# Relational layer: transfers tile by tile, more buffers for one-hots, passes of 15 steps, semaphore waits in place of a drain

### What is the reference?

```python
def _rgcn(x, edge_index, edge_type, weight, root, bias):
    src, dst = (edge_index[0], edge_index[1])
    msgs = x[src]
    out = x @ root + bias
    n = x.shape[0]
    for r in range(weight.shape[0]):
        mask = (edge_type == r).astype(x.dtype)
        sums = jax.ops.segment_sum(msgs * mask[:, None], dst, num_segments=n)
        cnt = jax.ops.segment_sum(mask, dst, num_segments=n)
        mean = sums / jnp.maximum(cnt, 1.0)[:, None]
        out = out + mean @ weight[r]
    return out
u = _rgcn(x, edge_index, edge_type, weight, root, bias)
z = jnp.concatenate([u, x], axis=1) @ w_gate + b_gate
h = jnp.tanh(u) * z + x * (1.0 - z)
```

### What was edited?

X is copied to memory one tile per step (steps 10 to 19) and the bias put in one tile per step (steps 30 to 39), in place of all of X ahead of the first weights and all of the bias at step 20. The ring of end one-hots has 4 places for 2, the start one-hots 8 for 4. A pass of the counts takes 15 steps (12 edge tiles in each of 14) for 16, so that the steps 75 to 79 count nothing. In the right half an addition into U waits by semaphore until the addition before it is done, in place of a drain of VectorE, and a root addition is followed by a drain.

```diff
@@ -2127,20 +2127,20 @@
 
             LEFT = range(0, NR * T)
             with ExitStack() as s3:
-                WIDE, PASSES, PER_PASS, OCTETS, RING = 2 * R, T // 2, NR * T // (T // 2), NT // 8, 2
+                WIDE, PASSES, PER_PASS, OCTETS, RING = 2 * R, T // 2, 15, NT // 8, 4
                 sb3 = lambda n, s, d=F32: s3.enter_context(nc.sbuf_tensor(f"pairs_{n}", s, d))
                 sem3 = lambda n, **k: semaphore(nc, s3, f"pairs_{n}", **k)
                 nodes, zeros = sb3("nodes", [SLOT, N], F16), sb3("zeros", [SLOT, R], BF16)
-                ends, starts = sb3("ends", [SLOT, RING, 8, R], BF16), sb3("starts", [SLOT, PACK, WIDE], BF16)
+                ends, starts = sb3("ends", [SLOT, RING, 8, R], BF16), sb3("starts", [SLOT, 8, WIDE], BF16)
                 counts = sb3("counts", [R, 2, T, R])
                 pair_ps = s3.enter_context(nc.psum_tensor("pairs_ps", [R, T, 256], F32))
                 numbered, zeroed, taken = sem3("numbered"), sem3("zeroed"), sem3("taken")
                 counts_out, c_fetched = sem3("counts_out", pool_dma=True), sem3("c_fetched", pool_dma=True)
                 ends_in = lanes(nc, s3, "pairs_ends_in", RING, pool_dma=True)
-                built, counted = lanes(nc, s3, "pairs_built", PACK), lanes(nc, s3, "pairs_counted", PACK)
-                shares = [12] * 3 + [11] * 12 + [0]
+                built, counted = lanes(nc, s3, "pairs_built", 8), lanes(nc, s3, "pairs_counted", 8)
+                shares = [12] * 14 + [0]
                 first = [sum(shares[:n]) for n in range(PER_PASS + 1)]
-                assert first[-1] == NT and len(shares) == PER_PASS
+                assert first[-1] == NT and len(shares) == PER_PASS and PASSES * PER_PASS < NR * T
                 with nc.Block() as block:
                     @block.gpsimd
                     def _(pool):
@@ -2154,7 +2154,7 @@
 
                         for e in range(PASSES * OCTETS):
                             if e >= RING:
-                                pool.wait_ge(counted[PACK - 1], 2 * (e - RING + 1))
+                                pool.wait_ge(counted[7], e - RING + 1)
                             o = e % OCTETS
                             pool.dma_start(ends[:, e % RING, :, :].rearrange("p j s -> p (j s)"),
                                            K.hot_table[:, 8 * o * R:8 * (o + 1) * R]).then_inc(ends_in[e % RING], 16)
@@ -2170,16 +2170,16 @@
 
                     @block.sync
                     def _(sp):
-                        sp.dma_start(kept[:, D:2 * D].rearrange("(t p) d -> p t d", p=R), K.X[:, :, :]).then_inc(x_kept, 16)
                         for q in range(W, KC):
                             load(sp, q)
                         load_for(sp, 2)
                         for n in LEFT:
                             load_for(sp, n + 3)
-                            if n == 2 * T:
-                                sp.wait_ge(x_kept, 16)
-                                for t in range(T):
-                                    sp.dma_start(U[:, t, :], I["L1_gnn_bias"].unsqueeze(0).broadcast_to([R, D])).then_inc(bias_in, 16)
+                            if T <= n < 2 * T:
+                                sp.dma_start(kept_rows(n % T, D, 2 * D), K.X[:, n % T, :]).then_inc(x_kept, 16)
+                            if 3 * T <= n < 4 * T:
+                                sp.wait_ge(x_kept, 16 * T)
+                                sp.dma_start(U[:, n % T, :], I["L1_gnn_bias"].unsqueeze(0).broadcast_to([R, D])).then_inc(bias_in, 16)
                             store(sp, n)
                         for u in range(2):
                             sp.wait_ge(stored[u], 16 * NR * T // 2)
@@ -2193,9 +2193,9 @@
                             empty(act, n)
                             high(act, n + 2)
                             p = n // PER_PASS
-                            if n % PER_PASS == PER_PASS - 2:
-                                for u in range(PACK):
-                                    act.wait_ge(counted[u], (p + 1) * NT // PACK)
+                            if p < PASSES and n % PER_PASS == PER_PASS - 2:
+                                for u in range(8):
+                                    act.wait_ge(counted[u], (p + 1) * OCTETS)
                                 if p:
                                     act.wait_ge(counts_out, 16 * p)
                                 act.activation(counts[:, :, :, :], pair_ps[:, :, 0:WIDE].rearrange("p b (a s) -> p a b s", a=2), ACT.Copy
@@ -2204,21 +2204,21 @@
                     @block.tensor
                     def _(pe):
                         def count(p, j):
-                            e, f, u = p * OCTETS + j // 8, p * NT // PACK + j // PACK, j % PACK
-                            if u == 0:
+                            e, u = p * OCTETS + j // 8, j % 8
+                            if j % PACK == 0:
                                 count.packed = pe.value_load(K.dst_tile[0:1, j // PACK:j // PACK + 1])
                             b = nc.s_assert_within((count.packed >> (4 * (j % PACK))) & 15, 0, T - 1, skip_runtime_bounds_check_because=
                                                    "sort_edges clamps each packed number to the node tiles there are")
-                            pe.wait_ge(built[u], f + 1)
-                            if j % 8 == 0:
+                            pe.wait_ge(built[u], e + 1)
+                            if u == 0:
                                 pe.wait_ge(ends_in[e % RING], 16 * (e // RING + 1))
-                            pe.matmul(pair_ps[:, ds(b, 1), 0:WIDE].rearrange("p a c -> p (a c)"), ends[:, e % RING, j % 8, :], starts[:, u, :],
+                            pe.matmul(pair_ps[:, ds(b, 1), 0:WIDE].rearrange("p a c -> p (a c)"), ends[:, e % RING, u, :], starts[:, u, :],
                                       start=False, stop=False, skip_group_check=True).then_inc(counted[u], 1)
 
                         pe.wait_ge(zeroed, 1)
                         for n in LEFT:
                             p, i = n // PER_PASS, n % PER_PASS
-                            if i == 0:
+                            if i == 0 and p < PASSES:
                                 if p:
                                     pe.wait_ge(taken, p)
                                 for k in range(T // 2):
@@ -2226,16 +2226,16 @@
                                               K.ident4b[:, :, :].rearrange("p a c -> p (a c)"), start=True, stop=False, skip_group_check=True)
 
                             def between(m):
-                                if m % 2 and m // 2 < shares[i]:
+                                if m % 2 and p < PASSES and m // 2 < shares[i]:
                                     count(p, first[i] + m // 2)
                             product(pe, n, between)
 
                     @block.vector
                     def _(dve):
                         def mark(p, j):
-                            f, u = p * NT // PACK + j // PACK, j % PACK
-                            if f:
-                                dve.wait_ge(counted[u], f)
+                            e, u = p * OCTETS + j // 8, j % 8
+                            if e:
+                                dve.wait_ge(counted[u], e)
                             dve.tensor_scalar(starts[:, u, :], nodes[:, p * WIDE:(p + 1) * WIDE], rec[:, j, SRCF:SRCF + 1],
                                               None, ALU.is_equal).then_inc(built[u], 1)
 
@@ -2245,8 +2245,9 @@
                         dve.wait_ge(numbered, 1)
                         for n in LEFT:
                             low(dve, n)
-                            for j in range(shares[n % PER_PASS]):
-                                mark(n // PER_PASS, first[n % PER_PASS] + j)
+                            if n < PASSES * PER_PASS:
+                                for j in range(shares[n % PER_PASS]):
+                                    mark(n // PER_PASS, first[n % PER_PASS] + j)
                             split_for(dve, n)
 
             with ExitStack() as s3:
@@ -2342,7 +2343,8 @@
                             b = nc.s_assert_within((absorb.packed >> (4 * (j % PACK))) & 15, 0, T - 1, skip_runtime_bounds_check_because=
                                                    "sort_edges clamps each packed number to the node tiles there are")
                             a = flat(U[:, ds(b, 1), v * HD:(v + 1) * HD])
-                            dve.drain()
+                            if s:
+                                dve.wait_ge(absorbed, s)
                             dve.wait_ge(summed, s + 1)
                             dve.tensor_tensor(a, a, ps_sum[s % BANKS][:, :], ALU.add).then_inc(absorbed, 1)
 
@@ -2351,6 +2353,7 @@
                             dve.drain()
                             dve.wait_ge(multiplied, n + 1)
                             dve.tensor_tensor(a, a, ps[n % 2][:, :], ALU.add).then_inc(copied[n % 2], 1)
+                            dve.drain()
 
```

### What does the profiler show before the change?

The page is one execution under the profiler, slowest core; times in us unless marked ns, Lnnn a source line. Parts: engine busy times, 40 slices in busy tenths (PEclk is TensorE's granted clock), DMA queues, the critical chain, the costliest instruction groups (busy, mean ns, idle before and its releaser), DMA issues. The chain is left out here.

```text
span 5013.3 us, 52963 instructions
## 1 busy us (share of the span) xinstructions
PE 3468.8 (69%) x15494; PEld 2430.0 (48%) x15494; DVE 2867.6 (57%) x4872; ACT 1361.4 (27%) x2236; POOL 1340.9 (27%) x1371
## 2 busy tenths in 40 slices
PE   1417767440497889899998889588615788844883
PEld 1216656220364666677775554346613432344772
DVE  4039965758564555577778865735575237433542
ACT  1012200243121222466666770112111100012431
POOL 4746657000043441232224430000000027202101
PEclk8759875665798999999999999798856899956996
DMA  2037724100233333455544541110200137216663
GB/s 73 3 91 192 172 75 134 34 0 4 75 115 118 108 108 116 131 160 152 156 139 136 147 146 77 39 42 32 54 4 8 45 96 199 69 41 166 217 221 126
DMA packets 223988, 504.13 MB, mean 101 GB/s; under 512 B 58520, under 2 KB 72408, under 8 KB 222385
## 3 DMA queue, kind: packets, MB, share of 16 engines
q0 software_dynamic: 105936, 250.80, 18.9%
q1 hardware_dynamic: 117825, 250.46, 15.2%
HBM read 407.79 MB, written 93.12 MB: 100 GB/s over the span
## 5 line engine op out<-in xcount | busy, mean ns | idle before, releaser
L2123 PE MATMUL l_ps<-l_w_high,l_left_high 128*125 128x512 f32 x1600 | 662.7, 414 | 122.3 <-DVE l_left_low L2091 122.0
L2123 PE MATMUL l_ps<-l_w_low,l_left_high 128*125 128x512 f32 x1600 | 662.6, 414 | 0.0
L2123 PE MATMUL l_ps<-l_w_high,l_left_low 128*125 128x512 f32 x1600 | 661.7, 414 | 0.0
L2278 POOL DMA_INDIRECT l1s_g<-Y,by_dst x336 | 326.3, 971 | 605.9 <-DVE l1s_g_low L2334 549.9
L2123 PEld LDWEIGHTS l_ps<-l_w_high,l_left_high 128*125 128x125 f32 x1600 | 301.9, 189 | 218.9 <-issue 151.7
L2239 DVE TENSOR_SCALAR pairs_starts<-pairs_nodes,by_dst 128x250 bf16<-128x250 f16 x840 | 230.8, 296 | 248.2 <-PE pairs_ps L2215 245.1
L2123 PEld LDWEIGHTS l_ps<-l_w_low,l_left_high 128*125 128x125 f32 x1600 | 302.2, 189 | 72.8 <-issue 2.0
L2123 PEld LDWEIGHTS l_ps<-l_w_high,l_left_low 128*125 128x125 f32 x1600 | 302.6, 189 | 71.2 <-issue 1.6
L2083 ACT ACTIVATE l_out<-l_ps 125x512 f32<-125x512 f32 x180 | 107.1, 595 | 764.3 <-PE l_ps L2123 725.6
L2347 DVE TENSOR_TENSOR X<-X,l1s_ps 125x512 f32 x336 | 231.1, 688 | 135.9 <-issue 127.7
L2091 DVE TENSOR_TENSOR l_left_low<-l_XT,l_left_high 128x1000 fp32r<-128x1000 f32 x200 | 239.2, 1196 | 121.1 <-ACT l_left_high L2087 94.2
(11 more groups left out here) (676 smaller groups left out, 7661.4 us busy)
## 6 DMA issues: line engine op xcount, KB each, us to landing
f_w<-in_L_ffn_w_dram SPq DMA_DIRECT2D x24, 2048.0 KB, 8.3
Y<-l_out SPq DMA_DIRECT2D x160, 250.0 KB
l_w<-in_L_gnn_weight_dram SPq DMA_DIRECT2D x128, 256.0 KB, 5.3
pairs_ends<-hot_table POOLq DMA_DIRECT2D x105, 250.0 KB, 3.4
f_results<-f_y SPq DMA_DIRECT2D x24, 500.0 KB
X<-in_x_dram SPq DMA_DIRECT2D x2, 5000.0 KB
l_gate_rows_in<-l_kept SPq DMA_DIRECT2D x10, 1000.0 KB
pair_count<-pairs_counts POOLq DMA_DIRECT2D x5, 1220.7 KB
```

The lines of the kernel that those rows point to most:

```text
L2123: last = pe.matmul(ps[u][:, :], a, b, start=m == 0, stop=m == len(todo) - 1)
L2278: pool.indirect_dma_start(g[:, s % GR, :], None, Y[v], bass.IndirectOffsetOnAxis(ap=K.by_dst[:, j, YROW:YROW + 1], axis=0)).then_inc(gathe ...
```

### How fast was the old version?

| | us |
|---|---|
| time, median of 3 runs | 5006.04 (5002.89 to 5014.45) |
| the profiled execution | 5015.4 |
| its span in the trace | 5013.3 |
| TensorE busy | 3468.8 (69%) |
| VectorE busy | 2867.6 (57%) |
| ScalarE busy | 1361.4 (27%) |
| GpSimd busy | 1340.9 (27%) |

### Faster or slower?

Faster: a run takes 3.9% less time than it did.

The changed kernel takes 4816.55 us (median of 4 runs, 4807.91 to 4818.03); the kernel before, run beside it, 5009.49 us. The ratio is 0.9612, 95% interval 0.9595 to 0.9629: 193 us faster. The profiled execution has a span of 4816.2 us for 5013.3 before.

A forecast was written before the change was run, and what follows sets the result against it. TensorE's products and counting matmuls pace the left half, with holes; VectorE the right half's last 40 steps. Savings 34 + 28 + 45 + 15 + 28 + 5 less 5 make 150 us, so 4856 us, range 4815 to 4910.

The forecast's parts named there:

- X ahead of the first weights: Start of the left half: all of X, 5 MB, goes out ahead of weight chunks 4 to 7; 34 us saved.
- The ten bias loads in a row at step 20: Left half: they stop the stores; one load per step hides a 27 us hole, 28 us with the slow clock.
- The forecast 5 us lost by spreading them: Steps 10 to 19 and 30 to 39, same bytes over queues 40% busy, plus drains after 20 root additions: 5 us lost.
- The end one-hots: Left half: counting matmuls wait 46.7 us, four waits at pass ends; four places instead of two save 45 us with the clock.
- The way to a slower time that the prediction named: Spread X and bias transfers delay weight chunks, stores and one-hots in 20 steps by 5 to 10 us; 5040 us, slower 0.02.
- Eight places for starts: Eight places for start one-hots: 5 us saved.
- The five steps without counts: Left half's end: TensorE idles about 2030 to 2052 while the last counts are written; five steps without counting save 15 us.
- The drains: Right half: 0.4 us off each of 100 additions in five-tile steps, 25 us of 40, plus 3 us from four-tile steps.
- That TensorE and the gathers would then bind: Right half, five-tile steps without the drain: TensorE and the gathers bind, so 25 us of 40 saved.

### Why was the prediction right in direction and 40 us too careful?

The kernel became 193 us faster, 4816.6 us; forecast were 150 us, 4856 us, in a range from 4815 to 4910 whose lower end the measured time only just clears. The main cause is that TensorE stands still less in the left half: from its first product to the first gather of the right half it was idle 92.5 us less, and its matmuls were 27.7 us shorter at a higher mean clock, 120.2 us of the 197 by which the traces differ. The start gave 37.6 us and the right half 40.0. Of the 120.2 us, 27.8 were the one hole behind the bias loads, 39.1 the four steps in which counting waited at a pass end (72.7 us before, 33.6 for the same steps after), 14.2 the end of the left half, and 39.1 lay in small pieces in the other 74 steps. No one part of the change is the cause of all that. What each is worth when it alone is undone in the changed kernel: the ring of four octets of end one-hots 80 us, X and bias tile by tile 66 us, eight places for start one-hots 46 us, waits in place of drains 41 us, passes of 15 steps 16.5 us. These add up to 249 us for 193 gained, so parts overlap. One overlap was measured, that of the ring with the spread transfers; the rest was not taken apart.

**X ahead of the first weights, forecast 34 us.** Right. From the block's start to the first product it took 48.6 us before and 11.0 after, 37.6 less.

**The ten bias loads in a row at step 20, forecast 28 us.** Right. The hole that they made, three steps later, took 27.8 us: step 23 was 34.7 us long before and 6.9 after. Put back together, X and bias whole cost 66 us. The forecast 5 us lost by spreading them is what the traces show too: the steps 15 to 19 take 45.9 us spread and 40.6 whole.

**The end one-hots, forecast 45 us.** The mechanism was right and part of the size was missed. Counting matmuls waited 46.7 us for them before and 11.3 after. With X and bias whole, two octets in place of four cost 61 us, about 50 of it at the four pass ends, where the forecast had 45 in all. With X and bias spread they cost 80 us, 57 of it at the pass ends: 5 MB in the steps 10 to 19 and 5 MB in 30 to 39 travel beside the one-hots, and only the deeper ring absorbs that (steps 33 to 40: 73.0 us with two octets, 58.0 with four). The way to a slower time that the prediction named, spread transfers holding up one-hots, thus exists; it was the ring that closed it. The Trainium skill, DMA: Bandwidth & Descriptors, in its section "Issuing engines are not separate DMA queues", says that starting transfers from several engines saves little but the sequencers' time to start them; by that, SyncE's transfers and GpSimd's one-hots share their engines, and the traces agree: with two octets the counting matmuls waited 72.0 us for one-hots with the transfers spread, and 53.1 us with X and bias whole.

**Eight places for starts, forecast 5 us.** This is the step that failed: the term was nine times too small. With four places back the kernel took 46 us more, ratio 0.9703 for 0.9612. VectorE's splitting and subtracting take 2.3 us in a step, as long as TensorE takes for four counts with their products, so with four places the stock ran out in most steps. The list of waits hardly showed it: TensorE's waits for VectorE, the two great holes taken off, came to under 5 us. The loss was in short holes in most steps, at the first product and at the first count, in part charged to "issue" (ahead of the counts' weight loads 52.8 us in 91 waits with four places put back, 15.5 in 8 with eight) and in part hidden in matmuls that counted as busy. VectorE's 245.1 us of waiting for places looked harmless, since VectorE was not the bottleneck. The length of a step would have told it: 24 products at 0.23 us and 11 counts at 0.115 make 6.8 us, and most steps before took 6.9 to 8.8.

**The five steps without counts, forecast 15 us.** Right: with passes of 16 steps back the kernel took 16.5 us more, and the gathers started 27.8 us after the last copy of the counts.

**The drains, forecast 28 us.** Right in mechanism, too small. With the drains back the kernel took 41 us more. A drain cost 0.45 us per addition (starts 1.11 us apart for 0.66), as forecast with 0.4, and the 20 steps with five tiles gained 27 us for the 25 forecast (224.4 before, 197.4 after). The rest came where little was expected: 10.5 us in the steps with four tiles (183 to 198, 141.8 us before, 131.3 after) for 3, and 3 us in the steps 80 to 99. That TensorE and the gathers would then bind was half right. The 100 drains of the five-tile steps are 45 us at 0.45 each, of which 27 came back, and VectorE's wait for ScalarE rose from 1.6 to 10.9 us in the steps 165 to 184. But the gathers are no bound of their own: they wait for buffers that VectorE frees, and ScalarE's wait for them fell from 57.6 to 36.4 us in the same steps. The Trainium skill, VectorE: DVE Perf Modes, in "The DRAIN you can't avoid", has it that a semaphore after each operation costs nothing extra. The trace agrees as far as it goes: with a wait at every addition the starts are 0.60 and 0.66 us apart for operations of 0.68 and 0.75 us, and no gap is left.

### What carries over to other kernels?

Compare the length of a whole step with the sum of its instructions before trusting the list of waits: here short holes, of which the trace shows about half as idle time, and much of that as "issue", were worth 46 us over 80 steps. A helper engine that fills places for the bottleneck needs places for the whole of its longest other work in a step: here that was 2.3 us, which TensorE fills with four counts and their products, and four places were too few. When transfers are moved from a burst into steady steps, deepen the prefetch rings that share the way with them; with two octets in place of four, spreading X and the bias cost some 29 us more in the steps concerned than with four.

### What did the runs show that was not expected?

- Starting transfers can itself take long. The ten bias loads of 500 KB kept SyncE's queue for 33.6 us, and the two stores started behind them took 3.55 and 6.29 us to issue, where 0.25 us is usual. In the changed kernel one X tile still took 6.86 us to issue at step 17, 7.5 us after GpSimd had started the counts' 1.2 MB.
- A hole costs more than its length: with two octets and X and bias whole, TensorE once waited 12.48 us for end one-hots, and then its products took 0.77 us for 0.48 for 4 us, at a granted clock of 0.50. In the left half the same matmuls took 578.2 us of busy time at a mean clock of 0.93 and 550.5 at 0.98.
- The end one-hots took longer to land, a median of 4.8 us for 3.4, in a kernel that was faster. With two octets put back it is 3.9 us, with X and bias whole 4.2, with both 3.8: the deeper ring itself lengthens the landing, and the spread transfers add to it.
